# Opening loads of a two-layer kernel in another order, with more spare products

### What is the reference?

```python
x = L0_attn_x                       # (8, 2048, 1024), one sequence a core
xn = _layernorm(x)                  # mean and variance over the 1024
s = recurrence(xn @ Wz.T, xn @ Wh.T)
g = _silu(ffn(xn, w_gate, w_up, w_down))   # 1024 -> 3072 -> 1024
x = x + s * g
...                                 # layer 1: attention and a mixing FFN, the same frame
```

### What was edited?

SyncE's queue asks at the start for tiles 0 to 3 only. Tiles 4 and 5 are asked for when tile 1's statistics are done, tiles 6 and 7 and the two small constants when tile 3's are. The identity is asked for by ScalarE's queue. Two of the three runs of spare products grow by 20 each, from 24 to 44 and from 10 to 30.

```diff
         xk_load(0)
-        i_tok = dma(SYN, ident[:], identd, i_sem)
-        for i in range(1, 8):
+        i_tok = dma(ACT, ident[:], identd, i_sem)
+        for i in range(1, 4):
             xk_load(i)
-        c_tok = dma(SYN, CB[:, 0:32], cb, c_sem)
-        c_tok = dma(SYN, ones[:], onesd, c_sem)
...
         ln0_transpose(0, True, False)
-        keep_warm(24)
+        keep_warm(44)
         ln0_stats(1)
+        SYN.after(ln0_tok[1])
+        xk_load(4)
+        xk_load(5)
         ln0_rstd(1)
...
         ln0_stats(3)
+        SYN.after(ln0_tok[3])
+        xk_load(6)
+        xk_load(7)
+        c_tok = dma(SYN, CB[:, 0:32], cb, c_sem)
+        c_tok = dma(SYN, ones[:], onesd, c_sem)
         ln0_copy(0, True)
...
         ln0_transpose(2)
-        keep_warm(10)
+        keep_warm(30)
```

### What did one profiled run look like?

How to read it: one execution, slowest core, us unless ns; L and a number is a source line. 1 busy time by engine, 2 the same in 40 slices (tenths; PEclk the granted TensorE clock), 3 DMA queues, 4 the chain that set the end, 5 groups by cost and what they waited for, 6 DMA issues and landing times.

```text
span 1165.3 us, 15111 instructions; the slowest of 8 cores (1163.4 to 1165.3 us)
## 1 busy us (share of the span) xinstructions
PE 1147.6 (98%) x5382; PEld 524.7 (45%) x5382; DVE 514.4 (44%) x606; ACT 291.1 (25%) x365; POOL 172.5 (15%) x321
## 2 busy tenths in 40 slices
PE   5999999999999999999999999999999999999998
PEld 3444444444444444444444444444444444444444
DVE  4233331555656764225566885011134343343343
ACT  4211111122123111112212723533112133322310
POOL 3222221111111111111011122221000000011121
PEclk8999999999999999999999999999999999999999
DMA  9996688544554675545552678984010112455676
GB/s 215 211 148 97 92 126 182 109 109 101 114 112 73 130 160 77 84 85 99 111 108 52 93 125 156 153 154 117 1 19 19 37 37 46 87 117 118 139 177 168
DMA packets 91401, 126.90 MB, mean 109 GB/s; under 512 B 48192, under 2 KB 48448, under 8 KB 91328
## 3 DMA queue, kind: packets, MB, share of 16 engines
q0 software_dynamic: 35200, 77.61, 40.6%
q1 hardware_dynamic: 56128, 48.33, 15.7%
HBM read 159.47 MB, written 20.97 MB: 155 GB/s over the span
## 4 chain that ended last, share of the span: by engine, by line
PE 98%; DMA 2%; DVE 0%; ACT 0%; issue 0%; SPq 0%; DVEq 0%; ACTq 0%; POOLq 0%
PE PS L156 97%; DMA S<-wg 1%; DMA S<-xtok 1%; PE PS L293 0%; ACT S L281 0%; DVE S L160 0%; ACT S L309 0%; DVE S L284 0%; SPq L127 0%; DVE S L889 0%; DVEq L63 0%; ACTq L63 0%; POOLq L63 0%
## 5 line engine op out<-in xcount | busy, mean ns | idle before, releaser
L156 PE MATMUL PS<-S 128*128 128x512 bf16 x5264 | 1135.9, 379 | 1.3 <-DMA S<-wg 1.3
L156 PEld LDWEIGHTS PS<-S 128*128 128x128 bf16 x5264 | 515.0, 98 | 620.2 <-issue 5.4
L160 DVE TENSOR_TENSOR S<-S,PS 128x512 bf16<-128x512 bf16 x96 | 66.0, 688 | 179.6 <-PE PS L156 170.2
L404 ACT ACTIVATE S<-PS 128x512 bf16<-128x512 f32 x96 | 57.3, 597 | 259.0 <-PE PS L156 192.9
L855 ACT ACTIVATE S<-PS,CB 128x2048 bf16<-128x2048 f32 x16 | 31.5, 1968 | 182.4 <-DVE CB L850 182.4
L848 DVE TENSOR_REDUCE CB<-PS 128x1 f32<-128x1024 f32 x32 | 39.2, 1225 | 72.3 <-PE PS L156 72.3
L127 POOL DMA_DIRECT2D S<-x1s x32 | 17.3, 539 | 337.2 <-DVE S L889 313.1
L127 POOL DMA_DIRECT2D S<-wg x48 | 28.7, 598 | 232.6 <-PE PS L156 230.0
L480 ACT ACTIVATE S<-PS 128x512 bf16<-128x512 f32 x32 | 19.1, 597 | 172.9 <-PE PS L156 172.9
L748 DVE SCALAR_TENSOR_TENSOR S<-S,PS 128x1024 f32<-128x1024 f32 x16 | 19.5, 1221 | 80.8 <-PE PS L156 79.7
L160 DVE TENSOR_TENSOR S<-PS,S 128x512 f32<-128x512 f32 (+1 forms) x33 | 22.3, 676 | 66.9 <-PE PS L156 66.6
(11 more groups left out here) (72 smaller groups left out, 429.9 us busy)
## 6 DMA issues: line engine op xcount, KB each, us to landing
S<-wg POOLq DMA_DIRECT2D x48, 256.0 KB, 5.1
S<-wu POOLq DMA_DIRECT2D x48, 256.0 KB, 5.8
S<-wd POOLq DMA_DIRECT2D x16, 768.0 KB, 8.0
S<-xtok SPq DMA_DIRECT2D x16, 512.0 KB, 9.9
S<-xt SPq DMA_DIRECT2D x16, 512.0 KB, 16.1
x1s<-S SPq DMA_DIRECT2D x16, 512.0 KB, 2.6
S<-x1s POOLq DMA_DIRECT2D x32, 256.0 KB, 5.9
out<-S SPq DMA_DIRECT2D x31, 256.0 KB, 4.8
```

The lines of the kernel that those rows point to most:

```text
L156: ins = te.matmul(dst, l, r, start=(i == 0), stop=(i == n - 1))
L160: return DVE.did(ve.tensor_mul(o, a, b))
L404: at = ACT.did(se.activation(sil, ps(bg), AF.Silu, scale=1.0 / 127.0))
```

### What were the times without the change?

| | |
|---|---|
| profiled execution, its own time | 1166.48 us |
| its span, slowest core (core 5) | 1165.3 us |
| TensorE busy, of the span | 1147.6 us, 98% |
| TensorE products (line 156) | 5264, mean 379 ns |
| first product on weights starts at | 20.50 us |
| share of TensorE in the chain that ended last | 98% |

### What did the forecast say?

The prediction took TensorE as the bound behind the first 40 us, 98% of the span. Its terms, 2.2 + 1.4 - 0.3 = 3.3 us gained, took 1167.4 to about 1164.1 us, range 1161.0 to 1167.4.

### Faster or slower?

The edit hardly moved the run time (+0.27%).

The kernel became slower, by little but beyond doubt: 1169.82 us (median of 8 runs, 1168.94 to 1171.24) against 1166.97 us, a ratio of 1.0027 with a 95% interval of 1.0018 to 1.0036. (The medians count every run and the ratio leaves out disturbed ones, so the two do not divide to the same figure.) The profiled execution took 1170.44 us, its slowest core 1169.4 us.

What follows compares the result with a forecast made beforehand.

Steps and rivals of the forecast that it cites:

- The weights would be there at 17 us: Kernel start: tile 1 lands about 1 us earlier, then the first weights take some 8 us instead of 10.44.
- The first product at 18.3 us: Start of TensorE's products: after weights, tile 2's transposes and 30 spare products, the first product comes 2.2 us earlier.
- 1.4 us from the clock: TensorE, 17.0 to 24.0 us at half clock: spares filling the gaps could gain 1.6 us, counted as 1.4.
- 0.3 us of new gaps: Among the first products: tiles 4 to 7 land later, and a late tile's norm costs 0.3 us.
- a way to slower: Near 30 us: half-clock spares delay transposes, tiles 6 and 7 collide with weights, TensorE starves some 5 us; 1170 us.

### Why was the prediction wrong?

It forecast a gain of 3.3 us, to 1164.1 us, with a range up to 1167.4; measured were 1169.82 us against 1166.97 before, 0.27% slower.

**The main cause is that the deferral let the DMA engines run dry.** Before, all eight tiles (4 MB) were queued from the start, and every core moved 274 to 301 GB/s from 10 to 14 us. With the change only four tiles are queued, and on the late cores they are all in at about 11 us. Tiles 4 and 5 wait for tile 1's statistics, and the weights for GpSimd's work on tile 0. On four of the eight cores both requests come at 10 to 11 us, too late to follow on, and the engines stand all but empty from 11 to 13 us (0 to 12 GB/s), which makes 82 to 119 GB/s from 10 to 14 us there. These four cores are the four that end late. The deferral alone took 1169.43 us (ratio 1.0021, 1.0011 to 1.0031), and everything but the deferral 1166.8 us (0.9998). When the late requests waited for tiles to land and so came before the engines had run out, the kernel took 1166.35 us (0.9995); with six tiles queued at the start and two deferred it took 1166.83 us (0.9997). In these kernels asking late cost nothing as long as something was left to move; asking with next to nothing left did.

**"The weights would be there at 17 us".** The step let tile 1 land 1 us earlier and the first weights take some 8 us, with the deferred tiles out of their way. On the four early cores the weights came sooner still, 5.8 to 6.5 us after their request (9.3 to 10.4 before), at 14.6 to 15.8 us. On the slowest core the step failed: tile 1's statistics began at 9.30 us (8.35 before), GpSimd asked for the weights at 11.00 (8.86 before), and they took 9.1 us, to 20.1. There the deferred tiles were not out of the way but were asked for at the same moment, at 10.98 us, with the engines about to run dry. Nothing needed by 28 us (eight tiles and the first two weight pairs) was dropped, so time in which the engines move nothing has to be made up. These are the slowest core's stretches of 2 us, first before and then after the change (PE, PEld, DVE, ACT, POOL busy us, granted clock, DMA share, GB/s):

```profile
10.00:12.00 2.00, 2.00 (x21) 2.00 (x20) 0.00 (x0) 1.74 (x3) 1.78 (x5) 1.00 0.99 272
12.00:14.00 2.00, 1.27 (x12) 1.00 (x10) 1.64 (x4) 1.79 (x3) 0.56 (x3) 1.00 0.91 281
```

```profile
10.00:12.00 2.00, 0.10 (x2) 0.13 (x3) 0.94 (x3) 1.39 (x2) 1.27 (x3) 1.00 0.27 109
12.00:14.00 2.00, 2.00 (x21) 2.00 (x21) 1.79 (x4) 1.91 (x3) 1.78 (x5) 1.00 0.27 55
```

By 16 us this core had moved 2.8 MB, and before the change 3.7 MB. Of the 0.9 MB between them, 0.8 is missing from 10 to 14 us and 0.3 from 2 to 4 us, where its first tile came late (without the deferral a late first tile cost nothing, 1166.8 us); 0.1 was made up at other times. The 0.9 MB at the 172 to 207 GB/s that it moved from 16 to 20 us are some 5 us, an estimate. Before, the first products of the second weight pair were the second half of this run of 16:

```profile
22.05 3.61 PE L156 MATMUL PS<-S 128*128 128x512 bf16 x16 [0.96 <-DMA S<-wu]
```

So they began at about 23.9 us; now they began at 27.96, 4.1 us later. The half clock after that wait took another 1.5 us (3.43 us for eight products against 1.89). Together that is 5.6 of the 6.0 us between the core's spans, 1163.4 and 1169.4 us. The 1.5 us were this core's alone: the other three late cores kept the full clock and ended at 1167.5 to 1167.8 us.

**"The first product at 18.3 us".** On the cores that ended early it was so: 18.1 to 18.7 us, and they ended 0.9 to 3.3 us earlier than in the profiled execution before. On the late ones it came at 19.3 to 21.4 us, and the two waits followed. The sum had been made on one core, and the time is that of the slowest of eight, which the change pulled apart: neighbours ended 5.0 us from each other on average, 0.7 before.

**"1.4 us from the clock".** More spare products were to fill TensorE's gaps and so to keep up its clock. But the half clock from 17 to 24 us belonged to the one core that the profile of before happened to show. Of the other seven only core 7 fell below full clock ahead of 24 us, to 0.83 from 14 to 17 and 0.65 from 17 to 20.5 us, and it ended at 1164.2. Core 3 of the same execution had the full clock there:

```profile
17.00:20.50 3.50, 2.46 (x25) 1.64 (x26) 3.19 (x6) 1.02 (x1) 0.98 (x3) 1.00 1.09 227
20.50:24.00 3.50, 2.54 (x13) 1.01 (x12) 0.47 (x2) 2.76 (x3) 2.11 (x6) 1.00 1.05 167
```

These are its stretches (PE, PEld, DVE, ACT, POOL busy us, granted clock 1.00, DMA share, GB/s): 2.54 us of products in 3.5, and the rest is waiting for weights. The slowest core's 1165.3 us had another core's 1165.2 us right beside it, so nothing was to be had from that core alone. The 40 spares by themselves took 1166.87 us (0.9999): on the slowest core the products ran at full clock and then waited for the weights. The spares did keep the clock up, but it was worth little. Over the 47 runs of the kernel before that the ratios count, 70 of 376 cores had a mean granted clock of 0.998 or less; they ended at 1164.8 us on average, the others at 1164.4. With the spares alone it was 2 of 72 cores. The Trainium skill, "TensorE: Matmul & The Clock Gate", § "HAM oscillation — how this bites in real kernels", describes a TensorE that waits for a transfer and so begins its next work at the low clock. The trace after the change agrees on its slowest core, in the 3.43 us after the 1.98 us wait, and not on core 4, which waited longer and ran the same eight products at full clock:

```profile
27.81 1.89 PE L156 MATMUL PS<-S 128*128 128x512 bf16 x8 [3.21 <-DMA S<-wg]
```

**"0.3 us of new gaps".** This term, the price of late tiles, should have been the largest: the four late cores ended 3.3 to 6.0 us later than the same cores before. The prediction also named a way to slower: spares at half clock push the transposes back, late tiles collide with later weights, and TensorE starves for some 5 us near 30 us, 1170 us in all. It has the time and nearly the place, by luck, for its mechanism is not the one found. The spares alone cost nothing, and neither did late tiles that met the weights in a queue that never ran dry (1166.35 and 1166.83 us).

**The identity.** The prediction gave its move to ScalarE's queue no term, and alone it cost nothing (1167.2 us, 1.0004). It did delay tile 0 on one core of each pair, whose statistics began at 6.4 to 7.2 us. With the deferral beside it the pairs were 5.0 us apart, with the deferral alone 2.5; the times, 1.0027 and 1.0021, are too close to say what that adds.

Open: why one of two neighbours gets its first tiles late. The Trainium skill, "HBM Reference", § "Specifications (TRN2)", says that the two cores of a pair share their memory's bandwidth. The traces agree in so far as in each of the five traces with the identity moved every pair of neighbours had one core with an early and one with a late first tile; no run here had one core at work alone.

### What carries over to other kernels?

Where the DMA engines are the limit of a prologue, look twice before a load that is needed anyway is asked for later: here that gained nothing measurable (0.9995 and 0.9997), and it lost as soon as the request waited for a result that came with next to nothing left to move. If loads must be put in order, let the next request wait for an early landing, so that there is always something left to move while the request is under way. Read the stretch on every core before summing: a clock loss or a wait on the one core shown may not be the time's, and a change can let one core of a pair end earlier and the other later.

### What was not expected of the hardware?

From the request at 10.98 us to the first bytes, on the late core, it took over 2 us with the engines empty (0 GB/s until 13.0 us). The other three late cores asked for tiles 4 and 5 at 10.6 to 11.1 us and moved nothing from 11.5 to 12.75 us. At the start of the same run, requests at 1.06 us moved their first bytes between 2.0 and 2.5 us on core 3, 1 to 1.4 us after being made. The Trainium skill, "DMA: Bandwidth & Descriptors", § "Latency and other measured facts", gives some 0.6 us to the first byte on such a queue; both measurements here are longer, and the measurement decides. What makes the second request slower than the first was not tried.
